# Two graph layers over a dense 8192 x 8192 matrix: layer 1 projects after its sum instead of before, and tiles are split whole in two slots

## What was changed

- A row of layer 1 is no longer projected before it is multiplied by the matrix. `g` is now `D_inv * (h - mean) * rstd` itself with D_inv in its last column, the accumulated row sum is multiplied by the centred W1 (with b1 in the last row) at the end (`project_row`), and `project_h` and `transpose_ag` go.
- The identity is added to the diagonal blocks of the raw tile before its split (`add_one`, 16 tiles), instead of adding g by a matmul with the identity.
- z is made block by block among the tiles of row 0, three blocks ahead, from a load of each block of x.
- Tiles are split whole, in two slots of a whole tile instead of four of half a tile; the slot of `a_hi` is released when its own matmuls are done.
- Double, late and fresh tiles alternate in a row; late sums are added to the spill by an accumulating DMA, not by VectorE from a loaded copy.
- The steps of a finished row stand at fixed numbers of whole tiles after it; the last scaling on ScalarE comes eight tiles after the row's end, with three buffers. All loops are unrolled.

```diff
--- before.py
+++ after.py
...
+def row_steps(row):
+    s, r = divmod(row, SB)
+    fresh = [("F", row, j) for j in range(SB * s, NB)]
+    double = [("D", row, j) for j in range(SB * s)]
+    late = [("L", SB * u + r, SB * (s - 1) + v) for u in range(s) for v in range(SB)]
+    mixed = fresh[:8]
+    for n, step in enumerate(double):
+        mixed += [step, late[n]] + fresh[8 + n:9 + n]
+    return mixed + fresh[8 + len(double):]
+def last_steps():
+    c = NB - SB
+    head = [(0, c), (0, c + 1), (0, c + 2), (1, c), (1, c + 1), (1, c + 2), (0, c + 3), (2, c), (1, c + 3),
+            (2, c + 1), (2, c + 2), (2, c + 3)]
+    return [("X", *at) for at in head + [(i, j) for i in range(3, NB) for j in range(c, NB)]]
+STEPS = [step for row in range(NB) for step in row_steps(row)] + last_steps()
+COUNT = len(STEPS)
...
+            def round_tile(t):
+                n = t % RAW
+                act.wait_ge(s_raw[n], 16 * (t // RAW + 1))
+                if t in DIAGONAL:
+                    act.wait_ge(s_diag, DIAGONAL.index(t) + 1)
+                if t >= 2:
+                    act.wait_ge(s_hifree, t - 1)
+                    act.wait_ge(s_lo, t - 1)
+                nc.scalar.activation(a_hi[:, t % 2, :, :],
+                                     raw[:, n * TILE:(n + 1) * TILE].rearrange("p (c m) -> p c m", c=KC),
+                                     ACT.Copy).then_inc(s_hi, 1)
...
+            for t in range(COUNT + 9):
+                if t < COUNT:
+                    round_tile(t)
+                if 2 <= t and t + 1 < NB:
+                    round_z(t + 1)
+                for row in ended0(t - 2):
+                    copy_row(row)
+                for row in owned(t - 2):
+                    copy_own(row)
+                for row in ended0(t - 3):
                     fetch_h(row)
...
+                for row in ended1(t - 3):
+                    relu(row)
+                for row in ended0(t - 6):
                     round_g(row)
...
+            def add_one(t):
+                n = t % RAW
+                dve.wait_ge(s_raw[n], 16 * (t // RAW + 1))
+                across = raw[:, n * TILE:n * TILE + KC * (MB + P)].rearrange("p (c m) -> p c m", c=KC)[:, :, 0:P]
+                nc.vector.tensor_tensor(across, across, ident[:, :].unsqueeze(1).to_broadcast([P, KC, P]), ALU.add
+                                        ).then_inc(s_diag, 1)
+            def rest_of_tile(t):
+                dve.wait_ge(s_hi, t + 1)
+                if t >= 2:
+                    dve.wait_ge(s_lofree, t - 1)
+                n = t % RAW
+                nc.vector.tensor_tensor(a_lo[:, t % 2, :, :],
+                                        raw[:, n * TILE:(n + 1) * TILE].rearrange("p (c m) -> p c m", c=KC),
+                                        a_hi[:, t % 2, :, :].bitcast(fp32), ALU.subtract).then_inc(s_lo, 1)
...
+            def scale_g(row):
+                dve.wait_ge(s_rstd, row + 1)
+                nc.vector.tensor_tensor(g_raw[:, :, 0:LAST], h_v[:, :, 0:LAST],
+                                        g_scale[:, :].unsqueeze(2).to_broadcast([P, KC, LAST]), ALU.mult
+                                        ).then_inc(s_gr, 1)
...
+            def copy_late(n):
+                dve.wait_ge(s_lofree, GROUPS[n][-1] + 1)
+                if n > 0:
+                    dve.wait_ge(s_latest, 16 * n)
+                nc.vector.tensor_copy(low_late, late[n % 2][:, :]).then_inc(s_sum, 1)
...
+            def add_low(row):
+                dve.wait_ge(s_lofree, END1[row] + 1)
+                if row == 0:
+                    dve.wait_ge(s_back, 16 * (2 * NB - 1))
+                if row >= 2:
+                    dve.wait_ge(s_pj, row - 1)
+                nc.vector.tensor_tensor(sum_t[row % 2][:, :], last_sum[row % 3][:, :], low_back[:, row, :], ALU.add
+                                        ).then_inc(s_acc, 1)
...
+            for t in range(COUNT + 5):
+                if t < COUNT:
+                    rest_of_tile(t)
+                if t + 2 in DIAGONAL:
+                    add_one(t + 2)
+                if 2 <= t and t + 1 < NB:
+                    rest_of_z(t + 1)
+                if t == 6:
+                    prepare_self()
+                if t == NB + 1:
+                    room_for_w1()
+                if t == NB + 8:
+                    centre_w1()
+                for row in ended1(t - 1):
+                    add_low(row)
+                for n in grouped(t - 2):
+                    copy_late(n)
+                for row in ended0(t - 3):
+                    measure(row)
+                for row in ended1(t - 3):
+                    residual(row)
+                for row in ended1(t - 4):
+                    measure_last(row)
+                for row in ended0(t - 5):
+                    scale_g(row)
+                for row in ended0(t - 6):
+                    rest_of_g(row)
+                for row in ended0(t - 7):
+                    normalise(row)
         @block.gpsimd
         def _(pool):
...
+            def powers(row):
                 pool.wait_ge(s_stat, row + 1)
...
+                nc.gpsimd.tensor_tensor(pow_in[:, 0:KC], mean_var[:, :, 1], eps[:, :], ALU.add).then_inc(s_pool, 1)
+                pool.wait_ge(s_pool, 3 * row + 1)
+                nc.gpsimd.tensor_tensor(pow_out[:, :], pow_in[:, :], minus_half[:, :], ALU.pow).then_inc(s_pool, 1)
+                pool.wait_ge(s_pool, 3 * row + 2)
+                at = dinv[:, row * KC:(row + 1) * KC]
+                nc.gpsimd.tensor_tensor(at, pow_out[:, KC:2 * KC], deg_pos[:, :], ALU.mult).then_inc(s_pool, 1)
+                pool.wait_ge(s_pool, 3 * row + 3)
+                nc.gpsimd.tensor_copy(g_raw[:, :, LAST], at)
+                nc.gpsimd.tensor_tensor(g_scale[:, :], pow_out[:, 0:KC], at, ALU.mult).then_inc(s_rstd, 1)
...
+            def project_row(row):
+                pe.wait_ge(s_acc, row + 1)
+                if row < 2:
+                    pe.wait_ge(s_sum, len(GROUPS))
+                else:
+                    pe.wait_ge(s_relu, row - 1)
+                for c in range(KC):
+                    done = nc.tensor.matmul(ps_out[row % 2][:, c, :], sum_t[row % 2][:, c * P:(c + 1) * P], w1c[:, :],
                                             start=True, stop=True)
...
-            def project_h(row):
-                for c in range(KC):
-                    last = nc.tensor.matmul(ps_hw[:, c * F:(c + 1) * F], acc_t[:, c * P:(c + 1) * P],
-                                            w1_sb[:, :], start=True, stop=True)
-                last.then_inc(s_hw, 1)
...
-            def transpose_ag(row):
-                pe.wait_ge(s_relu, row + 1)
-                for g in (g_lo, g_hi):
-                    nc.tensor.matmul(ps_tr[:, :], ident_r[:, :],
-                                     g[:, bass.ds(row, 1), :, :].rearrange("p o c f -> p (o c f)"),
-                                     start=g is g_lo, stop=False)
-                pe.wait_ge(s_ot, row + 1)
-                for c in range(KC):
-                    last = nc.tensor.matmul(ps_tr[:, c * P:(c + 1) * P], acc_t[:, c * P:(c + 1) * P],
-                                            ident[:, :], start=False, stop=c == KC - 1)
-                last.then_inc(s_tr, 1)
...
+            for t in range(COUNT + 2):
+                if t < COUNT:
+                    kind, row, col = STEPS[t]
+                    if kind in "FD":
+                        layer0_tile(t, row, col, kind == "D")
+                    elif kind == "L":
+                        late_tile(t, col)
+                    else:
+                        last_tile(t, row, col)
+                if t + AHEAD < NB:
+                    project_x(t + AHEAD)
+                if t == NB + 6:
+                    mean_of_w1()
+                for row in ended0(t - 1):
+                    turn_row(row)
+                for row in ended1(t - 1):
+                    project_row(row)
```

More of the change, by code:

```diff
@@ L36 @@
 KC = MB // P
+NB = 16
 SB = 4
+TILE = KC * MB
 RAW = 4
-HALF = KC // 2
-RING = 4
+STAGED = 4
+AHEAD = 3
+LAST = F - 1
 EPS = 1e-5
 TINY = 1.2e-38
+def row_steps(row):
[14 more added lines that the diff above has]
+COUNT = len(STEPS)
+END0 = [max(t for t, (kind, i, _) in enumerate(STEPS) if i == row and kind in "FD") for row in range(NB)]
+OWN = {row: max(t for t, (kind, i, _) in enumerate(STEPS) if i == row and kind == "D") for row in range(SB, NB)}
+END1 = [max(t for t, (kind, i, _) in enumerate(STEPS) if i == row and kind == "X") for row in range(NB)]
+LATE = [t for t, (kind, _, _) in enumerate(STEPS) if kind == "L"]
+GROUPS = [LATE[n:n + SB] for n in range(0, len(LATE), SB)]
+DIAGONAL = [t for t, (kind, i, j) in enumerate(STEPS) if kind in "LX" and i == j]
 def two_layers(nc, tiles, x_t, w0_t, w1_t, b0, b1, eye, out):
@@ L75, in row_halves @@
[L75 to L139, removed]
@@ L148, in two_layers, with ended1, grouped @@
+    def ended1(t):
+        return [row for row in range(NB) if END1[row] == t]
```

(204 more changed lines are left out.)

681 lines of the change are left out of this document (206 added, 475 removed).

## What the kernel has to compute

```python
def reference(x, adj, L0_gnn_W, L0_gnn_b, L1_gnn_W, L1_gnn_b):
    # x: 8192 x 128, adj: 8192 x 8192, all fp32
    neigh = adj @ x
    y = x @ W0[:, :128].T + neigh @ W0[:, 128:].T + b0
    x = layernorm(x + y)
    A_t = adj + eye(8192)
    D = A_t.sum(axis=1)
    D_inv = where(D > 0, D ** (-0.5), 0)
    A_norm = D_inv[:, None] * A_t * D_inv[None, :]
    HW = x @ W1.T + b1
    return layernorm(x + relu(A_norm @ HW))
```

## The kernel as it stood

| | |
|---|---|
| time, median of 3 runs | 1534.23 us (1533.57 to 1535.36) |
| span of the profiled execution | 1535.5 us |
| PE busy | 1487.5 us (97%), 6658 matmul instructions |
| VectorE (DVE) busy | 1148.0 us (75%) |
| ScalarE (ACT) busy | 945.3 us (62%) |
| GpSimd (POOL) busy | 232.5 us (15%) |
| mean granted TensorE clock | 0.996 |
| DMA | 475.8 MB, 310 GB/s over the span |
| PE busy in 500 to 900 us | 400.00 us of 400, 1782 matmuls |
| PE, DVE, ACT busy in 1400 to 1500 us | 90.64, 79.42, 69.92 us of 100, 401 matmuls |
| PE busy in 1500 to 1536 us | 21.67 us of 36 |
| split of half a tile, 128 x 1024 | ACT 1059 ns, DVE 1223 ns; each x832 |
| power of 128 x 8 on GpSimd | 2599 ns, x16 |

### One profiled run, no edit

The page is one execution under the profiler, slowest core; times in us unless marked ns, Lnnn a source line. Parts: engine busy times, 40 slices in busy tenths (PEclk is TensorE's granted clock), DMA queues, the critical chain, the costliest instruction groups (busy, mean ns, idle before and its releaser), DMA issues.

```text
span 1535.5 us, 21303 instructions
## 1 busy us (share of the span) xinstructions
PE 1487.5 (97%) x6658; PEld 1215.2 (79%) x6658; DVE 1148.0 (75%) x1355; ACT 945.3 (62%) x1050; POOL 232.5 (15%) x279
## 2 busy tenths in 40 slices
PE   7999999999999999999999999999999999998996
PEld 6877788888888888888888888888888887776764
DVE  5988897877879767776776776766766766878785
ACT  5777675665757555565656565555555554767665
POOL 0011100101010102010010200200200222243342
PEclk9999999999999999999999999999999999999998
DMA  8988997988879788877877786786787898888883
GB/s 307 391 346 343 357 373 293 345 325 327 343 275 383 291 298 297 321 291 293 327 290 297 292 323 258 276 324 254 290 304 274 331 378 309 301 316 305 298 315 132
DMA packets 72530, 475.80 MB, mean 310 GB/s; under 512 B 9200, under 2 KB 10352, under 8 KB 18736
## 3 DMA queue, kind: packets, MB, share of 16 engines
q1 hardware_dynamic: 62016, 441.02, 76.0%
q0 software_dynamic: 10480, 34.35, 6.3%
HBM read 458.03 MB, written 17.30 MB: 310 GB/s over the span
## 4 chain that ended last, share of the span: by engine, by line
PE 80%; POOL 6%; DVE 5%; issue 4%; ACT 3%; DMA 1%; SPq 0%; DVEq 0%; ACTq 0%; POOLq 0%
PE acc L773 40%; PE acc L778 20%; PE ps_late L773 11%; PE ps_late L778 6%; DVE a_lo L477 2%; POOL pow_out L660 2%; ACT a_hi L340 1%; ACT wide L405 1%; POOL pow_in L657 1%; DVE stats L490 1%; PE acc L789 1%; POOL shift L656 1%; POOL shift L663 1%; PE ps_hw L804 1%; DVE h L598 1%
## 5 line engine op out<-in xcount | busy, mean ns | idle before, releaser
L477 DVE TENSOR_TENSOR a_lo<-raw,a_hi 128x1024 fp32r<-128x1024 f32 x832 | 1005.2, 1223 | 321.5 <-ACT a_hi L340 282.5
L340 ACT ACTIVATE a_hi<-raw 128x1024 fp32r<-128x1024 f32 x832 | 866.5, 1059 | 442.8 <-PE acc L778 364.7
L773 PE MATMUL acc<-a_hi,z_lo 128*128 128x512 f32 x1024 | 405.6, 396 | 1.7 <-ACT a_hi L340 1.7
L773 PE MATMUL acc<-a_hi,z_hi 128*128 128x512 f32 x1024 | 398.9, 390 | 0.0
L778 PE MATMUL acc<-a_lo,z_hi 128*128 128x512 f32 x1024 | 317.2, 391 | 4.8 <-DVE a_lo L477 4.3
L773 PE MATMUL acc<-a_hi,g_lo 128*128 128x512 f32 x640 | 253.9, 397 | 7.0 <-ACT a_hi L340 7.0
L773 PE MATMUL acc<-a_hi,g_hi 128*128 128x512 f32 x640 | 250.0, 391 | 0.0
L778 PEld LDWEIGHTS acc<-a_lo,z_hi 128*128 128x128 f32 x1024 | 191.2, 188 | 49.7 <-DVE a_lo L477 10.3
L773 PEld LDWEIGHTS acc<-a_hi,z_lo 128*128 128x128 f32 x1024 | 192.3, 188 | 44.7 <-issue 2.6
L773 PEld LDWEIGHTS acc<-a_hi,z_hi 128*128 128x128 f32 x1024 | 192.4, 188 | 42.2 <-issue 2.9
L778 PE MATMUL acc<-a_lo,g_hi 128*128 128x512 f32 x640 | 201.4, 396 | 14.4 <-DVE a_lo L477 13.5
(11 more groups left out here) (83 smaller groups left out, 617.3 us busy)
## 6 DMA issues: line engine op xcount, KB each, us to landing
raw<-tiles SPq DMA_DIRECT2D x416, 1024.0 KB, 4.9
low_spill<-low POOLq DMA_DIRECT2D x35, 256.0 KB, 3.3
low<-low_spill POOLq DMA_DIRECT2D x20, 256.0 KB, 3.3
raw<-x_t SPq DMA_DIRECT2D x4, 1024.0 KB, 10.5
wide<-x_t POOLq DMA_DIRECT2D x16, 256.0 KB, 3.7
x_spill<-x POOLq DMA_DIRECT2D x15, 256.0 KB, 2.7
z_hi<-x_spill POOLq DMA_DIRECT2D x15, 256.0 KB, 5.3
z_lo<-low_spill POOLq DMA_DIRECT2D x15, 256.0 KB, 6.0
```

Source lines behind the costliest of these rows:

```text
L340: nc.scalar.activation(a_hi[:, n, :, :], raw[:, t % RAW, hh * HALF * MB:(hh + 1) * HALF * MB] .rearrange("p (c m) -> p c m", c=HALF), ACT. ...
L477: nc.vector.tensor_tensor(a_lo[:, n, :, :], raw[:, t % RAW, hh * HALF * MB:(hh + 1) * HALF * MB] .rearrange("p (c m) -> p c m", c=HALF), a ...
L773: nc.tensor.matmul(acc[:, :], part[:, c, :], a_hi[:, n, c, :], start=first and c + k == 0, stop=False)
```

## Measured

The kernel now needs 1.3% less time.

| | before | after |
|---|---|---|
| median time | 1534.8 us (1533.57 to 1535.58, 4 runs) | 1514.74 us (1512.5 to 1517.12, 4 runs) |
| ratio, 95% interval | 1 | 0.9873 (0.9859 to 0.9887) |
| span of the profiled execution | 1535.5 us | 1515.3 us |

The kernel became faster by 20 us, where 50 had been forecast; the time lies 7 us outside the range.

The account below looks back on a forecast made before the run. The prediction took TensorE to set the time in layer 0, and ScalarE's wait for powers to lengthen last-stage rows. Sum: 1534 - 17 - 35 - 4 + 6 = 1484 us, range 1464 to 1508.

Parts of the forecast that it names:

- The last stage, 35 us by the forecast: Last stage: scaling eight tiles after the row ends ScalarE's wait for powers; 12.3 us a row, 2.2 less, over 16 rows.
- Layer 0, 17 us by the forecast: Layer 0: projecting after the sum takes each finished row's projection, 1.06 us, out of TensorE's saturated stretch; 17 us go.
- two slots of whole tiles leave less slack: Row changes: whole-tile slots leave less slack than four halves while a finished row's small steps take VectorE; 6 us lost.
- The start, 4 us by the forecast: Start: three blocks of z first bring the first matmul from 27.2 to about 10 us; 4 to 5 us gained net.

## Afterwards

### Why the prediction was right in direction and wrong in size

The forecast was 1484 us, 50 less; the kernel took 1514.7, 20 less (ratio 0.9873, 0.9859 to 0.9887). The main cause of what was gained is that ScalarE no longer waits for GpSimd's powers in the last stage. The main cause of what was missing is two new waits on GpSimd: with both taken out of the changed kernel it took 1484.9 us (ratio 0.9667, 0.9649 to 0.9686). Of the 30 us that were missing, about 15 lie in layer 0 after its first row (4 us lost where 11 had been forecast as gained), 10 in the last stage and 5 at the start.

- **The last stage, 35 us by the forecast: right mechanism, and 25 us measured**, tile for tile, from the end of layer 0's last row on. A row there took 14.5 us because ScalarE stood 4.33 us for the powers before it scaled the row and split the next tiles. It now takes 11.8 us, less than the 12.3 expected; but only 13 rows, not 16, had taken 14.5, so that the two errors of the sum cancelled (13 x 2.7 is 35 too). That this wait was the limit is shown by the kernel before with its scaling two half tiles later and nothing else: it took 1518.2 us (ratio 0.987), a gain as large as the whole change's, and its rows fell to 12.3 us except where the single output buffer was still being stored. What the forecast lacked is the entry to the stage, a term that it did not have. GpSimd stood 56 us at a load of a low sum (the part of a row's sum that had been put aside in memory) that waits for the end of layer 0's last row, though its place was free long before; the store of a late sum queued behind it, and VectorE waited 8.28 us for that store. TensorE stood as long, and its granted clock was 0.50 for 10.2 us around and after the end of this wait and for 3.4 us after a second one, about 4 us more by estimate. With these loads waiting only for their own column the kernel took 1500.4 us, 0.012 less in the ratio, the clock read 1.00 throughout that time, and the stretch after layer 0 fell from 224.2 to 209.2 us. The wait stands in the changed kernel's program; the forecast took the entry over from the kernel before without a look at the order of GpSimd's transfers.

- **Layer 0, 17 us by the forecast of a projection taken out of the saturated stretch: right in kind, too large in size, and lost in rows 4 to 11.** The 1.06 us a row was busy time, whose end overlaps the next matmul. By the starts, the 12 short matmuls of a row change held the large ones apart for 1.25 us before (493.84 to 495.09) and the 4 that are left for 0.35 after (1073.83 to 1074.18): the projection is worth 0.90 us, 14 us in all. With g made one tile later, rows 4 to 7 took 66.7 us against 67.57 before, just this much less. In rows 12 to 15 0.65 us of it appears; where the rest went stays open. In rows 4 to 11 of the change as it was made a row became 1.4 to 1.8 us longer: tile for tile 12 us lost. Rows 1 to 3 gained 5.9 us, more than the projection: in the kernel before they were not saturated. VectorE waited 1.65 us for GpSimd's power at the change to row 1, and TensorE stood 1.44 us behind it.

- **The step that failed: "two slots of whole tiles leave less slack", priced at 6 us.** A loss at the row changes was named, but with a wrong cause and too small: in rows 4 to 11 it came to about 19 us (12 lost, 7 of the projection not gained), of which making g one tile later gave back 15.7. It is not the sum of the small steps against the slots. It is VectorE waiting 2.26 us before it scales g, because GpSimd's chain of powers takes 6.7 us. With g made one tile later, the same work in the same slots, rows 4 to 7 fell from 68.95 to 66.7 us and the kernel took 1496.8 us (ratio 0.9753). And the chain is that long because of the whole-tile split itself: an operation of GpSimd that begins beside it lasts until it ends, 2.15 us for four elements where it takes 0.20 alone. With the split given as two instructions, slots and order unchanged, the chain took 4.97 us and the kernel 1504.2 us (ratio 0.9788), although VectorE had 29 us more to do. Where the tile that waits is a double one, as in rows 12 to 15, the same wait of VectorE cost TensorE nothing. The kernel before showed it in the same way: the power took 2.6 us on average beside splits of 1.22 us, and the table of times was read as if that were its own length.

- **The start, 4 us by the forecast: nothing.** The first tile's matmul came at 14.2 us, not at 10: the first two of the three blocks of z waited 4.31 and 1.45 us for their loads of x, and each block took TensorE about 2.0 us, not 1.06. The tile's twelve matmuls ran 0.43 us apart instead of 0.23, another 2.6 us; the other thirteen blocks then took about 12 us inside row 0, as expected. Row 0 ended at 72.2 us, against 71.2 before.

That the kernel without the two waits comes out at 1484.9 us, next to the forecast's 1484, is partly luck. Against the terms of the sum it gained about 5 us more than the projection is worth in rows 1 to 3 and 3 more in the last stage, and the 6 us for the slack of the slots did not fall due; on the other side the projection was worth 3 us less than forecast, rows 8 to 11 lacked another 3 and the start 4.

The Trainium skill has a rule that fits the long chain of GpSimd, in "SBUF — State Buffer", section "Who interferes with whom": a VectorE instruction with two inputs in SBUF takes a read port that it shares with GpSimd, and a GpSimd instruction that reads SBUF waits for the whole of it. The trace agrees: the split reads raw and a_hi from SBUF, and 2.15 us from 496.71 ends where the split ends. With that rule, "splits twice as long" becomes the estimate "each blocked GpSimd operation up to 1.1 us longer" (a split of 2.29 us less one of 1.22).

### What to carry to other kernels

When an instruction is made longer to save its fixed cost, look for another engine that has to wait it out. Here small GpSimd operations beside VectorE's splits (two inputs in SBUF) lasted until the split that they met ended, so a chain of them must be given more distance, or the instruction kept short. In an engine that works in order, one early wait for a late event (here a load that waited 56 us) holds up everything behind it; walk through the queue of the engine that issues the transfers and ask of each wait whether what stands behind it is needed sooner. A stand of TensorE can cost more than its length, since its clock may be lower behind it. And where a step waits on the bottleneck's feeder, try moving that step alone first: changing one number in the kernel before gained as much as the rewrite.

### What the runs showed of the hardware that was not expected

- GpSimd's operations on 128 x 4 elements (add, multiply) took 0.20 us alone; the add took 1.08 us beside VectorE instructions of about 1.2 us and 2.15 us beside instructions of 2.29 us. The power on 128 x 8 took 1.67 us where the splits left it alone, 2.5 to 2.7 beside the short ones and 3.6 to 3.8 beside the long ones.
- In the changed kernel TensorE stood from 1302.6 to 1310.8 us, and its granted clock was 0.50 from 1306.6 to 1316.8 (large matmuls 0.43 us apart, against 0.23 at 1.00). The other two runs that kept the wait for the late sum's store show a fall there too; in the two runs without it, where no stand in that place was over 2 us, the clock stayed at 1.00.
- The first tile's matmuls stand 0.43 us apart in the changed kernel, twice the usual 0.23. Its trace has no record of the clock before 19.7 us, so the 1.00 that the profile prints there is no reading. The run with g one tile later has records from 11.4 us on: 1.00, then 0.50 from 14.8 to 18.2 us, which is where its first tile's matmuls stand 0.43 us apart, then 1.00 again.
- The mean of all matmuls in the saturated stretch of the kernel before, 0.2245 us, is not the pace of the large ones, since 14 short ones a row are counted with them; the large ones start 0.227 us apart.
- With the row-change wait gone, rows 9 to 11 came to 89 to 90 us and not to the 88.3 that the pace of their tiles gives (an estimate); ScalarE's waits for loads of tiles rose from 22.2 to 42.9 us over the whole run. That the loads are the next limit there was not tested.
